# Sixteen steps of identity products on TensorE are taken out of a two-layer transformer kernel

### What does this kernel compute?

```python
x = layernorm(x + windowed_attention(rmsnorm(x)))      # 16 heads of 64, windows of 64 with 16 memory keys, causal
x = layernorm(x + fp4_ffn(x))                          # FP4 quantise-dequantise of x, of the weights, of silu(g)*u
x = layernorm(x + attention_with_relative_bias(x))     # 16 heads of 64, 256 keys
x = layernorm(x + moe(x))                              # 16 experts, top 8, and a shared expert
# x is [16, 256, 128] float32
```

### What was edited?

The warm steps are removed from the list of steps and from the table; the later places are renumbered, so that the order of all that is left is as before on every engine. The branch that issued the products is gone too.

```diff
-        "warm": each(range(WARMS)),
...
-    "warm": (9, 10, 24, 25, 82, 89, 109, 110, 115, 133, 158, 159, 168, 169, 206, 207),
...
-WARMS = 16
...
-                elif kind == "warm":
-                    follow = [x for x in plan[plan.index(step):] if x[0] in ("V0", "V1")][0]
-                    done_of, older_of = (outs0_full, "O0") if follow[0] == "V0" else (outs1_full, "V1")
-                    if (older := done_of.before(follow, 2)):
-                        ready = o0_ready if follow[0] == "V0" else o1_ready
-                        pe.wait_ge(*ready.after((older_of, *older[1:])))
-                    elif follow[0] == "V1":
-                        pe.wait_ge(*o0_ready.after(last_v0))
-                    to = done_of.number[follow] % 2
-                    for _ in range(2):
-                        pe.matmul(outs[:, to, 0:P], ident[:, :], ident[:, :], start=True, stop=True)
```

More of the change, by code:

```diff
@@ L151 @@
 TIMETABLE = {
-    "rms": (0, 7),
-    "scale": (1, 13),
-    "mem": (11, 34),
[16 rows of a table removed]
[L171 to L176, removed]
-    "warm": (9, 10, 24, 25, 82, 89, 109, 110, 115, 133, 158, 159, 168, 169, 206, 207),
-    "norm_ffn0": (156, 242),
-    "line": (57,),
[13 rows of a table removed]
[L193 to L198, removed]
[8 rows of a table removed]
+        "rms": (0, 7),
+        "scale": (1, 11),
+        "mem": (9, 30),
[16 rows of a table added]
+        "gate": (101, 103, 177, 178),
+        "upper": (104, 105, 180, 181),
+        "qh": (106, 108, 111, 124, 126, 128, 130, 132, 133, 134, 107, 110, 112, 125, 127, 129, 131, 135, 136, 137,
+         182, 184, 186, 188, 193, 195, 198, 200, 203, 205, 183, 185, 187, 189, 194, 196, 199, 206, 208, 213),
+        "hT": (141, 143, 214, 221),
+        "down": (145, 223),
+        "norm_ffn0": (146, 226),
+        "line": (53,),
[13 rows of a table added]
+        "gates": (280, 343),
+        "route": (277, 286, 287, 296, 346, 347, 348, 349),
+        "combT": (307, 367),
+        "up": (322, 327, 331, 332, 336, 341, 342, 350, 355, 362, 364, 365, 375, 376, 384, 387, 388, 397, 398, 402,
+         406, 407, 416, 417, 425, 427, 432, 436, 439, 441, 452, 458, 459, 468),
+        "mix": (323, 328, 333, 334, 340, 344, 345, 354, 356, 363, 372, 374, 380, 381, 386, 392, 393, 399, 401, 413,
[8 rows of a table added]
 }
```

### What does the profiler show before the change?

The page is one execution under the profiler, slowest core; times in us unless marked ns, Lnnn a source line. Parts: engine busy times, 40 slices in busy tenths (PEclk is TensorE's granted clock), DMA queues, the critical chain, the costliest instruction groups (busy, mean ns, idle before and its releaser), DMA issues.

```text
span 201.2 us, 5251 instructions; the slowest of 8 cores (199.5 to 201.2 us)
## 1 busy us (share of the span) xinstructions
PE 189.1 (94%) x1840; PEld 159.7 (79%) x1840; DVE 164.2 (82%) x581; ACT 144.2 (72%) x401; POOL 80.7 (40%) x110
## 2 busy tenths in 40 slices
PE   7858999999999989899998999999999999999991
PEld 6747887899679987667685967877675999999990
DVE  1459999898999679989999889898892598769863
ACT  3366776856797505899769899969999477756752
POOL 3069313592252341620001200743313756958740
PEclk9999999999999999999999999999999999999999
DMA  5898000899914942004000000170405900391000
GB/s 109 176 226 184 2 5 3 95 153 270 203 23 110 192 136 105 0 0 119 3 2 0 3 0 0 28 249 3 156 7 123 297 0 0 54 325 48 3 28 26
DMA packets 11258, 17.43 MB, mean 87 GB/s; under 512 B 1632, under 2 KB 8416, under 8 KB 11232
## 3 DMA queue, kind: packets, MB, share of 16 engines
q1 hardware_dynamic: 11232, 17.10, 35.6%
HBM read 16.27 MB, written 0.82 MB: 85 GB/s over the span
## 4 chain that ended last, share of the span: by engine, by line
PE 66%; DVE 13%; ACT 8%; DMA 4%; POOL 4%; issue 2%; SPq 1%; DVEq 0%; ACTq 0%; POOLq 0%
PE shared L742 6%; PE shared L608 5%; ACT e L1011 5%; PE outs L727 4%; PE shared L610 4%; PE shared L609 4%; PE scores L799 4%; DMA ident_x<-in_ident_x 4%; PE turned L709 4%; PE turned L815 3%; PE outs L834 3%; DVE e L1155 3%; PE scores L685 2%; PE shared L767 2%; DVE e L1167 2%; PE turned L897 2%
## 5 line engine op out<-in xcount | busy, mean ns | idle before, releaser
L1011 ACT ACTIVATE e<-e,neg_max 128x256 f32<-128x256 f32 x64 | 31.6, 505 | 0.0
L974 ACT ACTIVATE pT<-turned 128x512 f32<-128x512 f32 (+1 forms) x48 | 25.9, 592 | 3.5 <-PE turned L815 3.2
L1386 POOL TENSOR_TENSOR h_lo<-pT,h_hi 128x256 fp32r<-128x256 f32 x31 | 22.4, 740 | 7.9 <-ACT h_hi L1056 7.7
L1155 DVE CUSTOM_DVE_ANT_0 e<-scores,bias 128x256 f32<-128x256 f32 x64 | 23.3, 419 | 2.4 <-PE scores L799 2.3
L608 PE MATMUL shared<-xT_hi,w_hi 128*128 128x256 f32 x64 | 20.0, 312 | 2.2 <-ACT kT L957 1.7
L1167 DVE TENSOR_SCALAR e<-e,inv_sum 128x256 f32<-128x256 f32 x64 | 19.9, 353 | 1.1
L799 PE MATMUL scores<-kT,qT 64*128 64x256 f32 x128 | 18.1, 401 | 0.9 <-DVE neg_max L1155 0.9
L1361 POOL TENSOR_TENSOR experts_lo<-raw,experts_hi 128x384 fp32r<-128x384 f32 x9 | 8.8, 1010 | 24.4 <-ACT experts_hi L943 24.4
L609 PE MATMUL shared<-xT_lo,w_hi 128*128 128x256 f32 x64 | 18.0, 282 | 0.0
L610 PE MATMUL shared<-xT_hi,w_lo 128*128 128x256 f32 x64 | 18.0, 281 | 0.0
L1356 POOL TENSOR_TENSOR e<-e,inv_sum 128x320 f32<-128x320 f32 x16 | 11.1, 722 | 16.2 <-DVE inv_sum L1144 16.2
(11 more groups left out here) (219 smaller groups left out, 567.8 us busy)
## 6 DMA issues: line engine op xcount, KB each, us to landing
bias<-line_scratch SPq DMA_DIRECT2D x16, 192.0 KB, 6.2
raw<-in_w_qkv SPq DMA_DIRECT2D x10, 256.0 KB, 7.4
v<-comb_scratch SPq DMA_DIRECT2D x4, 512.0 KB, 6.8
qT<-comb_scratch SPq DMA_DIRECT2D x4, 512.0 KB, 10.1
raw<-in_experts SPq DMA_DIRECT2D x3, 576.0 KB, 3.7
raw<-in_experts SPq DMA_DIRECT2D x2, 768.0 KB, 4.3
w_out<-in_w_out SPq DMA_DIRECT2D x2, 512.0 KB, 4.7
raw<-in_w_qkv SPq DMA_DIRECT2D x4, 128.0 KB, 4.8
```

The source lines that it names most:

```text
L974: act.activation(pT[0:rows, b, part], turned[0:rows, part], ACT.Copy).then_inc(ready.sem, 1)
L1011: ins = act.activation(part, part, ACT.Exp, bias=neg_max[:, b, c:c + 1], scale=-1.0, accum_out=prob_sum[:, b, c:c + 1])
L1155: dve.tensor_tensor_reduce(e[:, b, c * SEQ:(c + 1) * SEQ], scores[:, par, qt * SEQ:(qt + 1) * SEQ], bias[:, half * HALF + 2 * pair + par, ...
L1386: pool.tensor_tensor(h_lo[:, g % RING, :], h[:, g % 3 * SEQ:(g % 3 + 1) * SEQ], h_hi[:, g % RING, :].bitcast(F32), ALU.subtract).then_inc( ...
```

### How fast was the old version?

| | before |
|---|---|
| time, median of 3 | 204.91 us |
| profiled execution: span of its slowest core | 201.2 us |
| spans of the 8 cores | 199.5 to 201.2 us |
| mean granted TensorE clock of the 8 cores | 0.996 to 1.000 |
| PE busy | 189.1 us (94%) |
| DVE busy | 164.2 us (82%) |
| ACT busy | 144.2 us (72%) |
| POOL busy | 80.7 us (40%) |
| share of the last-ending chain on PE, DVE, ACT | 66%, 13%, 8% |

### What was predicted before the run?

The prediction took TensorE as the main bound up to about 92 us, where the products are taken out. Its sum was 204.9 - 2.0 (saved products) + 2.8 (fallen clock), or 205.7 us; range 202.3 to 209.5 us.

### Did it help?

The edit cost 1.2% of the run time.

The changed kernel takes 207.08 us (206.73 to 207.9, 4 runs) against 204.91 us: the ratio is 1.0123, with a 95% interval of 1.0083 to 1.0164, so it is 0.8 to 1.6% slower. Slow executions, nearly all of 224 to 226 us with cores at a granted clock near 0.82, came up on one chip with the kernel before as well as with a variant, and are left out of all ratios, counts and mean spans. The profiled execution shows the loss core by core.

A forecast was written before the change was run, and what follows sets the result against it.

The forecast's parts named there:

- The gap behind 72 us lets the clock fall on some cores: Without the products TensorE has only 0.41 us of work between about 71.9 and 74.6 us; the granted clock falls there.
- It costs 2.8 us on the chain: Some 4 us of projections and scores behind the gap run slower by a factor of 1.7, costing 2.8 us.
- 2 us are saved where the products are on the chain: Up to about 92 us, products hold 2.9 us of the chain of waits; removing them saves 2 us.
- A second fall before 20 us is possible and would cost as much again: In the thin stretch before 20 us the clock may fall too, costing another 2.8 us.
- the likeliest of the three cases: Whole kernel: time within 1% of before, chance 0.41; over 1% faster had 0.25, over 1% slower 0.34.

### Why the range held and the terms of the sum did not

**The main cause.** The identity products mostly kept TensorE's granted clock at its upper level through two thin stretches, the first 17 us and the layer norm at 72 us; without them the clock falls there to half, 1.2 instead of 2.4 GHz, for 3.4 us at a time, on some cores and not on others (six of eight at the layer norm in the profiled execution). In 80 core spans of one kernel that lacks only the four steps at the layer norm, cores without a fall took 200.3 us and cores with one 201.8 us: 1.5 us for a fall. The slowest of eight cores sets the time, so it is enough that one or two cores have both an early and a late one, as the slowest core of the changed kernel's profile does. The falls are not the whole loss; what else there is stands under what stays open.

**"The gap behind 72 us lets the clock fall on some cores": right.** Six of eight cores fell near 75 us. With these four steps put back alone, and the other twelve out, no core fell there, and the kernel was within 0.6% of before (ratio 1.0017, interval 0.9979 to 1.0056), while with all sixteen out, on other chips, it was 1.23% and 1.38% slower. The Trainium skill, in "TensorE: Matmul & The Clock Gate", Part 1, says that the gate's timing runs freely and does not start anew with a kernel. By that one and the same gap should catch some cores and spare others, and the trace agrees: the idle times of 1.45 and 1.05 us were the same on core 5, which stayed at 1.00, and on core 7, which went to 0.57.

**"It costs 2.8 us on the chain": too large by nearly half.** The mechanism was right and the size was off. The sum took 4 us of work, which at a factor of 1.7 would fill 6.8 us at the low level; that level lasted 3.4 us in all. The factor came from slow products at the start, where the profile gives a granted clock of 1.00, so no row shows it as the price of a lower clock; it was near all the same, as the projections behind the gap followed each other every 0.21 us at the low level and every 0.12 us at the upper one. From the transposes to the second set of scores core 7 took 7.58 us instead of 6.22, so 1.36 us, and over the whole span 1.5 us.

**"2 us are saved where the products are on the chain": wrong; this is the step that failed.** The sum counted them of the 2.9 us that the chain of waits gave to these products. With only those eight steps taken out the kernel took 203.11 us against 203.31 us (ratio 0.9985, interval 0.9952 to 1.0019): 0.2 us instead of 2. The chain of waits had named the products for 2.9 us, but a second path of nearly the same length ran beside it through VectorE, which was busy for 4.83 us of 5 from 55 to 60 us. Once TensorE came earlier it stood still for 0.93 us ahead of the transposes of the quantised x and for 0.91 us ahead of the next FFN products. That VectorE was nearly full was noted in the prediction, and still two thirds of the time were counted as won.

**"A second fall before 20 us is possible and would cost as much again": it came, on two of eight cores of the profiled execution.** It was left out of the likeliest sum, and its price, given as the same 2.8 us, was too high. With the early steps alone out, a fall near 18 us set a core back by 1.1 to 1.2 us, and the kernel took 203.92 us (ratio 1.0038, interval 0.9994 to 1.0081).

**The sum with the measured terms.** -0.2 for the dense steps, +1.5 for the late fall and +1.1 for an early one on the slowest core gives +2.4 us; measured was +2.17 us. The agreement is partly chance: the sum takes the slowest core to have both falls and leaves out the delay that cores without any fall show as well. That the time stayed in the range of 202.3 to 209.5 us was partly luck too. The forecast of +0.8 us was the difference of two terms that were both too large, and the likeliest of the three cases, within 1%, is not what the median shows (+1.2% by the ratio, though its interval reaches down to +0.8%).

**What stays open.** The parts taken one by one give -0.15%, +0.46% and +0.38%, in sum 0.7%, and all of them together +1.23% and +1.38%. Part of the difference may be that the slowest of eight cores meets a late fall on top of an early one only where both are possible, and part that the runs were on different chips.

In the changed kernel cores without a fall were late too: in its four executions the six spans with a mean clock of 0.993 and more average 201.7 us, against 200.3 us for the eight cores in the profile of before. In its profile the six cores without an early fall reached the transposes 1.2 us later than before on average with the clock at 1.00; on two of them 1.2 us had gone already by 15 us. On the chip where the kernel was run again such cores were at 201.9 us (three spans) against 201.3 us before (45 spans). So at least 0.9 us (1.2 us on six of eight cores) of the 2.5 us by which the profile's mean span grew is not the clock, as far as one profile of each kernel shows; whether it belongs to the change is open.

Besides, TensorE stood still for up to 1.6 us in all at the output products at 41 to 47 us in the profiles with all sixteen steps out, once on a core that had no fall and ended at 203.1 us, and for 0.23 us at most in the profile of before. Whether this belongs to the change wasn't isolated: the stalls also differ between the two chips, and with the dense, gap or early steps out alone there were hardly any (0.22 us at most), but with both the dense and the early steps out they came to 0.93 us on one core.

### What carries over to other kernels?

A product that nothing reads is not idle work if it fills a stretch in which TensorE would have little to do: look at what the granted clock does on every core, and not only on the slowest, ahead of and behind such a stretch, before it is taken out. Put fill where the engine waits for others (here four steps of sixteen, at the layer norm, brought back nearly all); in dense work it brought and cost nothing that could be told from no change. When the chain of waits names an instruction, its time is a gain only until the next-longest path takes over, and an engine that is 4.8 us busy of 5 beside it says that this is close.

### What did the runs show of the hardware that was not expected?

The late fall comes although TensorE is never idle for longer than 1.5 us at a stretch ahead of it: with only the gap steps out it was preceded, on three of eight cores, by idle times of 1.26 and 1.05 us with 0.41 us of transposes between them. Before the change a wait of 1.72 us at 10 us, with products ahead of it and behind it, was passed at 1.00 on the slowest core. But in the kernel without the dense steps, which is the same up to 46 us, waits of 1.78 and 1.74 us at that place were followed by a fall on two cores.

With all eight cores at it and TensorE busy for 94% of the span, the granted clock of the kernel before was 0.996 to 1.000 on every core of its profiled execution. On another chip 197 of 224 core spans of it were at 0.993 or more.
